# A delta-rule scan on one core: half of the gate by broadcast DMA, masked key rows by DMA, two buffers for split parts

**Profiler page.** How to read it: one execution, slowest core, us unless ns; L and a number is a source line. 1 busy time by engine, 2 the same in 40 slices (tenths; PEclk the granted TensorE clock), 3 DMA queues, 4 the chain that set the end, 5 groups by cost and what they waited for, 6 DMA issues and landing times. The chain is left out here.

```text
span 7660.4 us, 158862 instructions
## 1 busy us (share of the span) xinstructions
PE 6777.0 (88%) x56168; PEld 3698.8 (48%) x56168; DVE 4670.2 (61%) x7496; ACT 3835.0 (50%) x6068; POOL 2945.7 (38%) x2820
## 2 busy tenths in 40 slices
PE   8888699999999999989549978899999999973699
PEld 4444355555555555547336645333333333342466
DVE  6666566666666666658541146677777777765311
ACT  4555355555555555556522134466666666644211
POOL 0000677777777777741114300122222222220243
PEclk9999899999999999999769999899999999986799
DMA  4554443333432334227311146433333333252111
GB/s 134 165 156 155 69 60 44 46 45 41 62 46 40 45 46 55 36 43 217 110 35 58 49 149 207 134 87 84 83 88 82 85 84 83 75 186 83 43 58 44
DMA packets 1238752, 653.47 MB, mean 85 GB/s; under 512 B 650422, under 2 KB 1213116, under 8 KB 1238332
## 3 DMA queue, kind: packets, MB, share of 16 engines
q1 hardware_dynamic: 1219900, 597.26, 32.9%
q0 software_dynamic: 18432, 50.36, 2.1%
HBM read 360.34 MB, written 285.51 MB: 84 GB/s over the span
## 5 line engine op out<-in xcount | busy, mean ns | idle before, releaser
L312 ACT ACTIVATE state<-acc 128x1024 f32<-128x1024 f32 x1024 | 1048.8, 1024 | 1020.1 <-PE acc L244 1020.1
L297 DVE TENSOR_TENSOR acc<-acc,state 128x1024 f32<-128x1024 f32 x1024 | 1262.5, 1233 | 481.9 <-PE acc L216 462.0
L1994 DVE TENSOR_REDUCE atmx<-atqp 128x2 f32<-128x1024 f32 x1024 | 1252.6, 1224 | 404.1 <-PE atqp L1913 350.5
L2048 ACT ACTIVATE atal<-atkp 128x512 f32<-128x512 f32 x2048 | 1114.1, 599 | 681.3 <-PE atkp L1922 679.9
L244 PE MATMUL acc<-dm,kr 64*128 64x256 f32 x8192 | 1131.0, 392 | 17.7 <-issue 15.8
L192 POOL TENSOR_SCALAR kz<-kbuf,negq 128x512 f32<-128x512 f32 x256 | 655.8, 2562 | 638.9 <-PE acc L244 625.2
L244 PEld LDWEIGHTS acc<-dm,kr 64*128 64x128 f32 x8192 | 786.5, 187 | 88.6 <-issue 19.3
L1892 POOL TENSOR_SCALAR_AFFINE_SELECT atlow<-atal 128x512 f32<-128x512 f32 x512 | 324.8, 634 | 1214.1 <-ACT atal L2048 1214.1
L198 POOL TENSOR_SCALAR kr<-krow,rowaq 128x512 f32<-128x512 f32 x512 | 790.9, 1582 | 0.0
L1922 PE MATMUL atkp<-atqk 99*128 99x512 bf16 x2048 | 692.6, 387 | 53.5 <-DMA atqk<-atrow 3.7
L299 DVE TENSOR_TENSOR dm<-ret,colm 128x256 f32<-128x256 f32 x1024 | 435.1, 425 | 424.0 <-PE ret L226 424.0
(11 more groups left out here) (356 smaller groups left out, 9607.9 us busy)
## 6 DMA issues: line engine op xcount, KB each, us to landing
qk_dram<-prparts SPq DMA_DIRECT2D x384, 128.0 KB
atqk<-qk_dram SPq DMA_DIRECT2D x256, 192.0 KB, 3.0
atqk<-qk_dram SPq DMA_DIRECT2D x256, 128.0 KB, 2.8
v_rows_dram<-parts SPq DMA_DIRECT2D x32, 768.0 KB, 4.2
b_rows_dram<-parts SPq DMA_DIRECT2D x32, 768.0 KB, 6.5
rows<-v_rows_dram SPq DMA_DIRECT2D x64, 384.0 KB
rows<-b_rows_dram SPq DMA_DIRECT2D x256, 96.0 KB
xt<-in_L_attn_a_x_dram SPq DMA_DIRECT2D x32, 512.0 KB, 6.2
```

What stands on the lines that cost most here:

```text
L297: nc.vector.tensor_tensor(acc[:, u], acc[:, u], state[:, par, u], ALU.mult).then_inc(scaled_ready[u], 1)
L312: nc.scalar.activation(state[:, 1 - par, u], acc[:, u], ACT.Tanh).then_inc(state_ready[u], 1)
L1994: nc.vector.tensor_reduce(mx[:, e, 0, 2 * c:2 * c + 2], qp[:, c % 2], AX_X, ALU.max, negate=True).then_inc(mx_done, 1)
L2048: nc.scalar.activation(al[:, s, h], kp[:, w % 2], ACT.Exp).then_inc(ex_done, 1)
```

**Starting point.**

| what | value |
|---|---|
| time, median of 3 runs | 7654.54 us (7653.83 to 7661.63) |
| profiled execution: its own time, its span | 7662.13 us, 7660.4 us |
| PE, DVE, ACT, POOL busy, share of the span | 88%, 61%, 50%, 38% |
| stretch 100 to 480 us (projection): PE busy, granted clock, DMA share | 338.43 of 380 us, 0.94, 0.53 |
| stretch 1000 to 2000 us (scan): PE busy, granted clock, DMA share, rate | 962.88 of 1000 us, 0.98, 0.34, 46 GB/s |
| stretch 3300 to 3400 us (end of the scan): DMA share, rate | 0.11, 16 GB/s |
| highest DMA rate of the 40 slices | 217 GB/s, at a share of 0.7 |
| first DMA issue of the scan; rows of block 2 issued (8 steps done) | 783.18 us; 872.77 us |

**Task.**

```python
xp = silu(layernorm(x) @ W_in.T)                      # (b, t, 256)
k, v, q = (heads of xp @ W_k.T, W_v.T, W_q.T)          # 8 heads of 32
beta = sigmoid(heads of xp @ W_beta.T + b_beta)
def step(S, k, v, q, beta):                            # S: (b, h, 32, 32), 512 steps
    kn = k / (norm(k) + 1e-6)
    delta = v - einsum('bhij,bhj->bhi', S, kn)
    S = tanh(beta[..., None] * S + delta[..., None] * kn[..., None, :])
    Sq = einsum('bhij,bhj->bhi', S, q)
    return S, Sq * silu(Sq)
```

**Modification.** In the scan, beta of unit 0 is now stored in fp32 (`bF`), and a DMA brings it into SBUF with each row repeated on 32 partitions (`beta0`, 4 steps at a time, two slots: 4 DMAs of 512 KB per slot); VectorE multiplies it by the state straight into `acc`. Unit 1 keeps the matmul. The value matmuls stand ahead of the outer product of the other unit. The masked rows `kr` are written by 16 small DMAs per block into a tile cleared once, and GpSimd makes only kz and qz. The k and q chunks come in quarters, and VectorE widens the first block. In the projection, `parts` has two buffers, used in turn; for the first four batches beta goes out in fp32, for the others in parts.

```diff
 # scan_phase, SyncE
+            for z in range(4):
+                for q in range(4):
+                    sp.dma_start(kr[32 * z + q:32 * z + 32:4, e, :, :, z % 2, 32 * q:32 * q + 32].rearrange("c t u j -> c (t u) j"),
+                                 kN[now].rearrange("t (u z) (c q j) -> z q c (t u) j", u=2, q=4, j=32)[z, q]).then_inc(rows_loaded[e], 16)
+        def load_beta(m, r):
+            now = bass.ds(m * TS + 4 * r, 4)
+            for q in range(4):
+                sp.dma_start(beta0[32 * q:32 * q + 32, r], bF[now, q].rearrange("t z c -> t (z c)").partition_broadcast(32)
+                             ).then_inc(beta_loaded[r], 16)
...
-                sp.wait_ge(ret_ready[1], m * TS + TS)
+                if beta_ahead:
+                    sp.wait_ge(scaled_ready[0], m * TS + 4)
+                    load_beta(m + 1, 0)
+                    sp.wait_ge(scaled_ready[0], m * TS + TS)
+                    load_beta(m + 1, 1)
+                sp.wait_ge(outer_ready[1], m * TS + TS + AHEAD)
                 if rows_ahead:
                     load_rows(m + 2, e)
...
 # scan_phase, GpSimd: expand
-                for a in (0, 1):
-                    for q in range(4):
-                        nc.gpsimd.tensor_scalar(kr[:, e, :, :, a, 32 * q:32 * q + 32], krow[:, r, at],
-                                                rowaq[:, a, q:q + 1], None, ALU.mult).then_inc(expanded, 1)
 # scan_phase, TensorE
-                    spread_beta(1, t, e, k)
+                    spread_beta(t, e, k)
                     outer(0, t, e, k)
                     retrieve(1, t, par, e, k)
                     readout(1, t, par, lambda g: qz[:, (s - 1) // TS % 2, (s - 1) % TS, g])
...
-                        spread_beta(0, t + 1, e2, k2)
+                        spread_values(0, e2, k2)
                         outer(1, t, e, k)
                         retrieve(0, t + 1, 1 - par, e2, k2)
                         readout(0, t + 1, 1 - par, lambda g: qz[:, e, k, g])
+                        spread_values(1, e2, k2)
 # scan_phase, VectorE: the first block, then each step
+            for q in range(4):
+                nc.vector.tensor_scalar(kz[:, 0, :, :, q::4], kbuf[:, 0, :, 0:TS].rearrange("p (g c) t -> p t g c", c=8),
+                                        negq[:, q:q + 1], None, ALU.mult).then_inc(expanded, 1)
+                nc.vector.tensor_scalar(qz[:, 0, :, :, 8 * q:8 * q + 8], qbuf[:, 0, :, 0:TS].rearrange("p (g c) t -> p t g c", c=8),
+                                        headq[:, q:q + 1], None, ALU.mult).then_inc(expanded, 1)
+            def step(m, k, t, par):
+                if k % 4 == 0:
+                    dve.wait_ge(beta_loaded[k // 4], m * BETALOADS + BETALOADS)
+                dve.wait_ge(state_ready[0], t + 1)
+                nc.vector.tensor_tensor(acc[:, 0], beta0[:, k // 4, k % 4], state[:, par, 0], ALU.mult).then_inc(scaled_ready[0], 1)
+                delta(0, t)
+                dve.wait_ge(beta_ready, t + 1)
+                nc.vector.tensor_tensor(acc[:, 1], acc[:, 1], state[:, par, 1], ALU.mult).then_inc(scaled_ready[1], 1)
+                delta(1, t)
 # project_phase
-        parts = sb("parts", [P, 3, 2048], BF16)
+        parts = sb("parts", [P, 2, 3, 2048], BF16)
...
-            def first_part(n):
-                wait(act, vb_stored, n * 32)
+            def first_part(n, e, uses):
+                wait(act, vb_stored[e], uses * 32)
```

More of the change, by code:

```diff
@@ L47, in make_identity, with scan_phase @@
                             pattern=[[-1, P]], channel_multiplier=1).then_inc(ready, 1)
-def scan_phase(nc, kT, qT, kN, vR, bR, cell, T):
+def scan_phase(nc, kT, qT, kN, vR, bR, bF, cell, T):
     TC, TS = 32, 8
@@ L65, in scan_phase @@
         kr = sb("kr", [P, 2, TS, 2, 2, P])
-        rows = sb("rows", [P, 2, TS, 2, 512], BF16)
+        rows_v = sb("rows_v", [P, 2, TS, 256], BF16)
+        rows_vb = sb("rows_vb", [P, 2, TS, 512], BF16)
+        beta0 = sb("beta0", [P, 2, 4, 1024])
         dm = sb("dm", [P, 2, 256])
@@ L79, in scan_phase @@
         sq = ps("sq", [P, 2, 512])
-        consts_made, masks_done, rows_cleared = map(sem, ("s_cmade", "s_masks", "s_rclear"))
+        consts_made, masks_done, rows_cleared, acc_opened = map(sem, ("s_cmade", "s_masks", "s_rclear", "s_open"))
         state_ready = [sem(f"s_state{u}") for u in (0, 1)]
-        beta_ready = [sem(f"s_beta{u}") for u in (0, 1)]
+        beta_ready = sem("s_beta")
         scaled_ready = [sem(f"s_scaled{u}") for u in (0, 1)]
@@ L91, in scan_phase @@
         rows_loaded = [sem(f"s_rows{e}") for e in (0, 1)]
+        beta_loaded = [sem(f"s_bload{r}") for r in (0, 1)]
         stored = [sem(f"s_stored{e}") for e in (0, 1)]
@@ L94, in scan_phase @@
         AHEAD = 16
[L95 to L98, removed]
+        EX = 8
+        CONSTS = 18
+        LOADS = 8 * 16
+        ROWLOADS, STORES, BETALOADS = 22 * 16, 8 * 16, 4 * 16
         NS, LOOP = T // TS, 8
@@ L104, in _, with load_chunk @@
         def _(sp):
[L105 to L111, removed]
+            def load_chunk(c, r, quarters):
+                part, at = bass.ds(c // (P // TC), 1), bass.ds(c % (P // TC) * TC, TC)
+                for j in quarters:
+                    g = slice(16 * j, 16 * j + 16)
+                    sp.dma_start(kbuf[:, r, g], kT[part, :, g, at].rearrange("o p g t -> p (o g) t")).then_inc(loaded[r], 16)
+                    sp.dma_start(qbuf[:, r, g], qT[part, :, g, at].rearrange("o p g t -> p (o g) t")).then_inc(loaded[r], 16)
@@ L113, in load_rows @@
             def load_rows(m, e):
                 now = bass.ds(m * TS, TS)
-                sp.dma_start(rows[12:60, e, :, :, 0:256], vR[now].rearrange("t u z k c -> (z k) (t u) c")).then_inc(rows_loaded[e], 16)
+                for u, dst in enumerate((rows_v, rows_vb)):
+                    sp.dma_start(dst[12:60, e, :, 0:256], vR[now, u].rearrange("t z k c -> (z k) t c")).then_inc(rows_loaded[e], 16)
                 for w in (0, 1):
                     for h in (0, 1):
-                        sp.dma_start(rows[64 * w:64 * w + 12, e, :, :, 256 * h:256 * h + 256].rearrange("k t u c -> k (t u) c"),
-                                     bR[now, :, 2 * w + h].rearrange("t u k c -> k (t u) c")).then_inc(rows_loaded[e], 16)
+                        sp.dma_start(rows_vb[64 * w:64 * w + 12, e, :, 256 * h:256 * h + 256],
+                                     bR[now, 2 * w + h].rearrange("t k c -> k t c")).then_inc(rows_loaded[e], 16)
@@ L136, in after, with piece @@
                 store(m, e)
-            load_chunk(0, 0)
-            sp.wait_ge(rows_cleared, 2)
+            def piece(n, k):
+                c = k // 4 + (2 if k % 4 >= 2 else 1)
+                return n * 2 + c, c % 2, [(k + 2) % 4]
+            load_chunk(0, 0, range(4))
+            sp.wait_ge(rows_cleared, 3)
+            load_beta(0, 0)
             load_rows(0, 0)
+            load_beta(0, 1)
+            sp.wait_ge(rows_cleared, 6)
             load_rows(1, 1)
-            load_chunk(1, 1)
+            load_chunk(1, 1, (0, 1))
             with sp.Fori(0, NS // 8 - 1) as n:
                 for k in range(8):
-                    after(n * 8 + k, k % 2, True, (n * 2 + 2 + k // 4, k // 4) if k % 4 == 2 else None)
+                    block_ahead(n * 8 + k, k % 2, True, True, piece(n, k))
             for m in range(NS - 8, NS):
-                after(m, m % 2, m + 2 < NS, None)
+                block_ahead(m, m % 2, m + 1 < NS, m + 2 < NS, piece(NS // 8 - 1, m % 8) if m % 8 < 2 else None)
             for u in (0, 1):
@@ L166, in _ @@
             nc.gpsimd.memset(spread_b[:], 0.0).then_inc(consts_made, 1)
[L167 removed]
+            pool.wait_ge(consts_made, 4)
             select(headq[:], [[-32, 4]], 0, 1, ALU.is_ge, 0.0)
[L169 to L170 removed]
             select(col4[:], [[-32, 4], [-4, 8]], 0, 1, ALU.is_ge, 0.0)
[L172 removed]
+            pool.wait_ge(consts_made, 6)
             select(headq[:], [[32, 4]], 31, -1, ALU.is_ge, 0.0)
@@ L175, in _ @@
             for s in range(3):
-                pool.wait_ge(consts_made, 11 + 3 * s)
+                pool.wait_ge(consts_made, 8 + 3 * s)
                 select(spread_v[:].rearrange("p (z c q) -> p z c q", z=4, c=8), [[-12, 4], [0, 8], [-1, 4]], -12 - 4 * s, 1, ALU.not_equal, 1.0)
@@ L179, in _ @@
                     if w:
-                        pool.wait_ge(consts_made, 13 + 3 * s)
+                        pool.wait_ge(consts_made, 10 + 3 * s)
                     select(spread_b[:].rearrange("p (q j) -> p q j", q=4), [[-1, 4], [0, 32]], -64 * w - 4 * s, 1, ALU.not_equal, 1.0)
@@ L183, in _ @@
             pool.wait_ge(consts_made, CONSTS)
-            pool.wait_ge(masks_done, 3)
+            pool.wait_ge(masks_done, 2)
             def expand(m, r, k, e):
@@ L195, in expand @@
                                             headq[:, q:q + 1], None, ALU.mult).then_inc(expanded, 1)
-                for a in (0, 1):
-                    for q in range(4):
```

(126 more changed lines are left out.)

6 lines of the change are left out of this document (1 added, 5 removed).

**Effect.** New time over old: 1.0044, so close to no change.

The changed kernel took 7687.12 us (median of 6 runs, 7683.73 to 7691.59), the kernel before, timed again in 6 runs, 7652.99 us: a ratio of 1.0044, 95% interval 1.0031 to 1.0057. It is 34 us slower, where 7520 us had been forecast.

What follows compares the result with a forecast made beforehand. The prediction took unit 1's tanh, beta and outer product to bound one scan half, and TensorE the projection. Gains of 60 + 55 + 20 = 135 us gave 7520 us, range 7430 to 7615.

Steps and rivals of the forecast that it cites:

- 60 us of steps: Scan: one half step stays at about 2.43 us, the other falls to about 2.32; 0.12 us in each of 512 steps.
- 55 us of projection: Projection: two `parts` buffers remove ScalarE's wait for the store; at most 75 us gained, 55 taken.
- 20 us at the scan's start: Scan's first step: eight kr instructions on GpSimd, 12.7 us, go and VectorE widens faster; more DMA issues give some back.
- late beta loads: Scan, rival: each of 128 beta loads 2 us late loses 256 us, about 7775 us; chance about one in nine.
- The bound: Projection: TensorE, busy 89%, is the next limit, so its 2.4 us wait a tile caps the gain at 75 us.
- the price of the beta loads: Scan: 2 MB per four steps takes 9.7 us of 19.5 available; DMA engines busy a third, so no cost was summed.

**Why the prediction was wrong.**

The forecast was 7520 us, from three gains (60 us of steps, 55 us of projection, 20 us at the scan's start), with late beta loads held to one chance in nine. The kernel took 7687 us. The main cause of the outcome: beta's loads stood in the one queue from which SyncE issues all loads and stores of the scan in order. Their turn came 31 us after a block's first issue, 2 MB then took some 13.6 us to arrive, and so a block of eight steps, 37.7 us of work, took 43 us. With the very same beta loads issued on ScalarE's queue, over several steps, the kernel took 7446 us, 241 us less; with beta spread by matmul again, 7435 us.

**The time of a step came out, and in part by luck.** Forecast: the half with unit 1's beta keeps 2.43 us, bound by tanh, beta and then the outer product in TensorE's order, the other half falls to 2.32 us, 4.75 us in all. Measured: 4.71 us, against 4.88 before; the halves took 2.47 and 2.24 us, and beta of unit 1 did still wait for tanh. But with beta of both units on TensorE and the rest of the change kept, each half took 2.38 or 2.39 us, 4.77 us a step, where the forecast's reasoning holds both halves at 2.43 us. So 0.11 of the 0.17 us came without the beta DMA; that the value matmuls moved ahead brought them is likely, but they were not tried alone. Beta by DMA itself was worth 0.06 us a step, 31 us in 512 steps, as the loop through the other unit's beta stayed.

**The projection's mechanism was right and its size was off.** Forecast: two buffers take away ScalarE's wait for the store, TensorE's wait behind it was 2.4 us a tile, so 75 us at most, and 55 were taken. Measured: 126 us, and the two buffers alone gave all of it (kernel 7536 us). The bound failed because it left TensorE's own work at its length. Before, TensorE worked 338 of 380 us at a granted clock of 0.94, and its mean v-and-beta matmul, half of which stand behind the wait, took 685 ns; in one tile (305 to 324 us) the eight ahead of the wait spanned 3.44 us at a granted clock of 1.00, the eight behind it 5.24 us at 0.60 to 0.75. Without the wait it was busy all 380 us at 1.00, and that matmul took 592 ns. 16 of them a tile and 32 tiles make 16 x 32 x 0.093 = 48 us beyond the idle time, an estimate from the means; 75 + 48 = 123 us is close to the 126 us measured.

**The start** gained 13.7 us, not 20: from the scan's first DMA to VectorE's first product it took 50.4 us before (783.18 to 833.59) and 36.7 us after (656.97 to 693.67), where TensorE's first matmul of the scan waited for the kr loads.

**The step that failed was the price of the beta loads.** The sum put them at nothing and held late loads to one chance in nine, on two grounds: the load of one slot, 2 MB at the page's best rate of 217 GB/s, takes 9.7 us of the 19.5 us of four steps, and a DMA share of a third leaves room. That counts the time from when the slot is free. But the load came up only 31 us after the block's first issue, 12 us later than the slot was free, behind 6 row loads, 16 kr loads (14.7 us to issue), the chunk and 8 stores (6.9 us), and it then took 13.6 us, not 9.7. The issues of the queue had not been summed, though the timeline of SyncE before allowed a rough estimate, and a share of the engines says nothing of a queue that issues in order:

```profile
953.63 0.66 SPq L107 DMA_DIRECT2D kbuf<-kT_dram  x1
954.41 9.35 SPq L108 DMA_DIRECT2D qbuf<-qT_dram  x1
964.32 10.50 SPq L110 DMA_DIRECT2D krow<-kN_dram  x4
975.14 6.28 SPq L123 DMA_DIRECT2D cell_dram<-qo  x8
```

Eight stores take 6.3 us to issue there, and the q chunk of 1 MB, right behind a k chunk of the same size and shape that issued in 0.66 us, takes 9.35 us. So there was a sign before the change that a large transfer holds up the issue of what follows. After it, four row loads that took 1.8 us to issue behind a quarter of beta took 5.6 us behind all of it, and with beta moved ahead of the q chunk, the chunk's issue took 8.3 us instead of 1.2. With beta by matmul SyncE issued a whole block in 25 us (1075.29 to 1100.61); beta's bytes came on top of that, not beside it.

Three runs separate this from its rivals. Order: with the beta load moved ahead of the chunk and the stores, the wait for beta fell from 149 to 27 us in 2000 us, but a wait of 242 us for the stores came in its place, and the kernel took 7771 us. Other orders on the one queue were not tried. Rate of the DMA engines: on two queues they carried 150 GB/s instead of 136 and the wait for beta fell to 11 us. How much of that the spacing of ScalarE's issues brought was not separated. Number of DMAs: with a quarter of the bytes in the same eight loads (three quarters of that beta left out) the kernel took 7392 us.

The account: 7520 forecast, less 71 us for the larger gain of the projection and 27 us for that of the steps (0.17 x 512 = 87 us, not 60), plus 6 us for the smaller one at the start, make 7428 us. With a quarter of beta's bytes, where no wait for beta is left, the kernel took 7392 us: 36 us more were gained, which the forecast didn't have. Most of them show where the loop over eight blocks turns. There a block took longer than the 39.0 us of the others before, by 66 us in seven turns together; with a quarter of beta's bytes it took longer than 37.7 us by 33 us together. What shortened the turns was not looked into. From 7392 to the 7687 us measured are 295 us, which beta's bytes cost in the one queue; the second queue gave back 241 us of them. The prediction had named late loads as its rival, each of 128 loads 2 us late, at a price of 256 us. That is near, though not as it was worked out: the first of a block's two slots came late, and a block took some 5 us longer (43.0 against 37.7 us). Its chance was what was wrong.

**What to carry to other kernels.**

Before loads are added to a queue, sum what that queue issues in one period of the loop, in the order in which it issues it, and see at which moment the new load's turn comes; the share of the DMA engines doesn't answer that. Where large transfers and many small ones must alternate, try two queues: here that took the kernel from 7687 to 7446 us. And before work is moved off an engine, check which loop closes the period: beta of one unit left TensorE, but the other unit's beta kept its loop, and the steps gained 31 us by 512 loads of 512 KB. Even on the second queue the kernel, at 7446 us, was no faster than with both betas by matmul, at 7435 us.

**What the runs showed of the hardware.**

With the same transfers on two queues the kernel finished 241 us sooner. The Trainium skill, page "DMA: Bandwidth & Descriptors", section "Issuing engines are not separate DMA queues", says that DMAs started by different engines run on the same 16 DMA engines, and that issuing from several only saves time on the sequencer, "which is usually small relative to the DMA itself". The first half fits these runs: the share of those 16 engines rose from 0.73 to 0.77, and the rate from 136 to 150 GB/s. The second half, that the time saved is usually small, does not describe this case: the time that beta's loads waited for their turn on SyncE was the limit, and the second queue was worth 3% of the kernel.

The issue of one DMA is not of fixed length. A beta load took 0.31 us at the least and 2.6 us at the most to issue, a kr load of 16 KB 0.68 us at the least and 3.6 us at the most. That a full queue makes the difference was only inferred from what stood ahead of it; kr made by GpSimd again beside beta by DMA was not tried.

In the projection the wait of 2.4 us a tile also cost clock: granted 0.94 with the wait, 1.00 without it, and on the mean 685 ns against 592 ns for the v-and-beta matmuls, eight of the 16 of a tile standing behind the wait.
